# First SAGE convolution: the residual in another tile, made and stored at another point of the slot

### What does this kernel compute?

```python
def _sage_conv(x, src, dst, Wl, bl, Wr):
    msg_sum = segment_sum(x[src], dst)
    deg = segment_sum(ones, dst)
    agg = msg_sum / maximum(deg, 1.0)[:, None]
    return agg @ Wl.T + bl + x @ Wr.T
h = relu(_sage_conv(x, src, dst, W1l, b1l, W1r))
out = _sage_conv(h, src, dst, W2l, b2l, W2r)
x = layernorm(x + out)
```

### What does the change do?

The residual lies over `rest` instead of over `mean`. VectorE makes it at tick 11, after the last reader of `rest`, instead of at tick 7. SyncE stores it in the middle of the slot, ahead of the fifth store of counts and so ahead of the slot's adjacency; in slots with four groups of counts or fewer it is stored where it was. The wait for the residual's store goes from `mean` at tick 1 to `rest` at tick 8 (in the second convolution to the first `rest`).

```diff
@@ -253,7 +253,7 @@
         (x_rows, x_T, mean, h_T, rest, inv_deg, count_row), fin_end = lay(
             FIN, ("x_rows", [P, CHUNK_TILES, P], f32), ("x_T", [P, CHUNK], f32), ("mean", [P, CHUNK], f32), ("h_T", [P, CHUNK], f32),
             ("rest", [P, CHUNK], f32), ("inv_deg", [P, 2, CHUNK], f32), ("count_row", [P, 2, COUNT_UNITS * UNIT * 2 * RELATIONS], f32))
-        residual = mean
+        residual = rest
         normed_rows = h_T[:, :].rearrange("p (t f) -> p t f", f=P)
         (second_odd,), _ = lay(fin_end - 1920, ("second_odd", [P, CHUNK], f32))
         second_residual = [x_rows[:, :, :].rearrange("p t f -> p (t f)"), second_odd]
@@ -759,6 +759,12 @@
                 cols = chunk_tiles(c) * P
                 sp.dma_start(adjacency[h][:, 0:NODE_TILES, 0:cols].rearrange("p h c -> p (h c)"), adjacency_d[c]).then_inc(adjacency_in[h], 16)
 
+            def store_residual(c):
+                cols = chunk_tiles(c) * P
+                sp.wait_ge(residual_made, c + 1)
+                sp.dma_start(residual_d[:, c * CHUNK:c * CHUNK + cols], residual[:, 0:cols]).then_inc(residual_out, 16)
+
+            RESIDUAL_AT = 4
             sp.wait_ge(spilled, 48)
             for s in range(SLOTS):
 
@@ -775,6 +781,8 @@
                         sp.dma_start(x_rows[0:LAST_NODES, 0, :], a["x"][c * CHUNK:N_NODES, :]).then_inc(rows_in, 16)
                 if s < CHUNKS:
                     for n in range(groups_of(s)):
+                        if n == RESIDUAL_AT and s >= 2:
+                            store_residual(s - 2)
                         i = groups_before(s) + n
                         cols = min(COUNT_UNITS, units_of(s) - n * COUNT_UNITS) * UNIT * 2 * RELATIONS
                         first = (units_before(s) + n * COUNT_UNITS) * UNIT * 2 * RELATIONS
@@ -791,10 +799,8 @@
                     sp.dma_start(lo_d, lo_plain[:, :]).then_inc(dense_codes_out, 16)
                     sp.wait_ge(rel_kept, SPANS - FIRST_DENSE_SPAN)
                     sp.dma_start(rel_d, rel_code[:, :]).then_inc(dense_codes_out, 16)
-                if 2 <= s < CHUNKS + 2:
-                    c, cols = s - 2, chunk_tiles(s - 2) * P
-                    sp.wait_ge(residual_made, c + 1)
-                    sp.dma_start(residual_d[:, c * CHUNK:c * CHUNK + cols], residual[:, 0:cols]).then_inc(residual_out, 16)
+                if 2 <= s < CHUNKS + 2 and not (s < CHUNKS and groups_of(s) > RESIDUAL_AT):
+                    store_residual(s - 2)
                 if s == CHUNKS:
                     sp.wait_ge(counts_out[0], 16 * -(-(groups_before(CHUNKS - 1) + groups_of(CHUNKS - 1)) // 2))
                     sp.wait_ge(counts_out[1], 16 * ((groups_before(CHUNKS - 1) + groups_of(CHUNKS - 1)) // 2))
@@ -1089,28 +1095,26 @@
                     vec.wait_ge(chunk_summed, k + 1)
                     if conv == 0:
                         vec.wait_ge(degrees_inverted, c + 1)
-                        vec.wait_ge(residual_out, 16 * k)
                         inverse_of = inv_deg[:, c % 2, 0:cols]
                     else:
-                        if k == CHUNKS:
-                            vec.wait_ge(residual_out, 16 * CHUNKS)
                         vec.wait_ge(second_in[(k - CHUNKS) % 2], 32 * ((k - CHUNKS) // 2 + 1))
                         vec.wait_ge(sage_psum, k)
                         inverse_of = inv_deg[:, (k - CHUNKS) % 2, 0:cols]
                     vec.tensor_tensor(mean[:, 0:cols], bank[SUM_BANKS[k % 2]][:, 0:cols], inverse_of, ALU.mult).then_inc(averaged, 1)
                 if conv == 0:
-                    if tick == 7:
-                        vec.wait_ge(back_psum, k + 1)
-                        if k == 0:
-                            vec.wait_ge(bias_in, 16 * 7)
-                        vec.scalar_tensor_tensor(out=residual[:, 0:cols], in0=even[:, 0:cols], scalar=bias[:, 1:2], in1=x_T[:, 0:cols], op0=ALU.add, op1=ALU.add).then_inc(residual_made, 1)
                     if tick == 8:
                         vec.wait_ge(high_made, k + 1)
                         vec.wait_ge(middle_made, k)
+                        vec.wait_ge(residual_out, 16 * k)
                         vec.tensor_tensor(by_tile(rest), by_tile(odd), pieces(0), ALU.subtract).then_inc(rest_made, 1)
                     if tick == 10:
                         vec.wait_ge(middle_made, k + 1)
                         vec.tensor_tensor(pieces(2), by_tile(rest), pieces(1), ALU.subtract).then_inc(low_made, 1)
+                    if tick == 11:
+                        if k == 0:
+                            vec.wait_ge(bias_in, 16 * 7)
+                        vec.wait_ge(low_made, k + 1)
+                        vec.scalar_tensor_tensor(out=residual[:, 0:cols], in0=even[:, 0:cols], scalar=bias[:, 1:2], in1=x_T[:, 0:cols], op0=ALU.add, op1=ALU.add).then_inc(residual_made, 1)
                 else:
                     seen, n = k - CHUNKS, (k - CHUNKS) % 2
                     rows = typed_rows[:, n, 0:tiles, :]
@@ -1139,6 +1143,8 @@
                         vec.wait_ge(high_made, X1_SPLITS + seen + 1)
                         vec.wait_ge(normed, seen + 1)
                         vec.wait_ge(middle_made, X1_SPLITS + seen)
+                        if seen == 0:
+                            vec.wait_ge(residual_out, 16 * CHUNKS)
                         vec.tensor_tensor(by_tile(rest), normed_rows[:, 0:tiles, :], rows[:, :, 0:P], ALU.subtract).then_inc(rest_made, 1)
                     if tick == 17:
                         vec.wait_ge(middle_made, X1_SPLITS + seen + 1)
```

### Where does the old version spend its time?

One profiled execution on the slowest core, in us unless ns is written; L12 is line 12 of the kernel. 1 busy time (PEld: TensorE's weight loads), 2 busy tenths in 40 slices (PEclk: granted clock), 3 DMA queues, 4 the chain that ended last, 5 costly groups with the idle time before them and its releaser, 6 DMA issues. The chain is left out here.

```text
span 6204.9 us, 91554 instructions
## 1 busy us (share of the span) xinstructions
PE 4668.1 (75%) x34588; PEld 2948.8 (48%) x34588; DVE 2967.2 (48%) x7467; ACT 1295.8 (21%) x2385; POOL 3578.5 (58%) x3576
## 2 busy tenths in 40 slices
PE   2677778997666666666666557888889888989988
PEld 1455446664333333333333334555555555555555
DVE  5767665114888887787886221112222212222222
ACT  2544443001343343343343000000000000000000
POOL 5000000003777777777777766777777677777776
PEclk6788889998788887887877668999999999999999
DMA  3221222654444444444454335656555555555554
GB/s 87 108 99 72 102 102 85 231 218 155 132 141 137 131 140 137 129 140 137 121 146 133 97 95 179 195 164 195 192 172 188 162 191 161 164 166 166 168 163 124
DMA packets 428453, 903.90 MB, mean 146 GB/s; under 512 B 71170, under 2 KB 335116, under 8 KB 406124
## 3 DMA queue, kind: packets, MB, share of 16 engines
q0 software_dynamic: 169216, 348.44, 20.5%
q1 hardware_dynamic: 129028, 454.04, 20.2%
q10 hardware_dynamic: 129768, 95.53, 4.9%
HBM read 692.22 MB, written 205.05 MB: 145 GB/s over the span
## 5 line engine op out<-in xcount | busy, mean ns | idle before, releaser
L1404 POOL DMA_INDIRECT messages<-table,src_rows x2552 | 2579.4, 1011 | 863.8 <-issue 751.4
L1455 PE MATMUL couple_bank<-slices,pieces 128*128 128x384 fp8e4 x10290 | 1807.8, 333 | 0.0
L1455 PEld LDWEIGHTS couple_bank<-slices,pieces 128*128 128x128 bf16 x10290 | 1005.5, 100 | 651.6 <-issue 62.6
L1417 PE MATMUL bank<-group_hot,messages 128*128 128x120 bf16 x10476 | 794.1, 234 | 456.9 <-DMA messages<-table,src_rows 297.9
L1693 DVE TENSOR_TENSOR sums<-sums,bank 128x120 f32 x873 | 236.4, 271 | 1863.4 <-PE bank L1417 1825.5
L1404 POOL DMA_INDIRECT messages<-table,rel_rows x940 | 914.0, 972 | 341.8 <-issue 279.3
L1417 PEld LDWEIGHTS bank<-group_hot,messages 128*128 128x128 bf16 x10476 | 700.1, 107 | 673.9 <-issue 570.0
L1681 DVE TENSOR_SCALAR rel_hot<-couple_bank,rel_dense 128x490 bf16<-128x490 f32 x1344 | 952.7, 709 | 0.0
L1563 ACT CAST stage<-couple_bank 128x980 fp8e4<-128x980 f32 x672 | 655.4, 975 | 1122.4 <-PE couple_bank L1433 1121.2
L1433 PE MATMUL couple_bank<-rel_hot,lo_dense_hot 128*128 128x490 bf16 x1344 | 477.5, 444 | 461.0 <-ACT stage L1563 320.2
L1385 POOL IOTA iota_rel_i<- 128x250 int32 (+1 forms) x2 | 1.5, 778 | 1349.5 <-DMA table<-typed_rows 1349.5
(11 more groups left out here) (269 smaller groups left out, 3618.1 us busy)
## 6 DMA issues: line engine op xcount, KB each, us to landing
slices<-relations_d SPq DMA_DIRECT2D x70, 1200.0 KB
slices<-relations_d SPq DMA_DIRECT2D x70, 1152.0 KB, 5.5
adjacency_d<-adjacency SPq DMA_DIRECT2D x15, 4704.0 KB, 14.5
adjacency<-adjacency_d SPq DMA_DIRECT2D x15, 4704.0 KB, 14.9
relations_d<-stage ACTq DMA_DIRECT2D x84, 500.0 KB
messages<-table,src_rows POOLq DMA_INDIRECT x2552
relations_d<-stage ACTq DMA_DIRECT2D x84, 480.0 KB
inverse<-inverse_d SPq DMA_DIRECT2D x52, 640.0 KB, 5.9
```

What stands on the lines that cost most here:

```text
L1404: pool.indirect_dma_start(messages[:, i % MESSAGES, t, 0:ROWS[v]], None, GATHERED[v], bass.IndirectOffsetOnAxis(ap=rows[:, e:e + 1], axis= ...
L1417: mm = pe.matmul(to[:, 0:GROUP_COLS], messages[:, i % MESSAGES, t, piece * P:(piece + 1) * P], group_hot[:, i % MESSAGES, t, :], start=(t ...
L1455: mm = pe.matmul(bank[DENSE_BANKS[K % 2]][:, 0:CHUNK], pieces[M % PIECE_RING][:, tile % PIECE_TILES, piece * P:(piece + 1) * P], slice_of_ ...
```

### How long did it take before?

| | us |
|---|---|
| three runs | 6200.7, 6208.33, 6208.05 |
| median | 6208.05 |
| span of the profiled execution | 6204.9 |
| PE (matmul) busy | 4668.1 (75%) |
| DVE (VectorE) busy | 2967.2 (48%) |
| ACT (ScalarE) busy | 1295.8 (21%) |
| POOL (GpSimd) busy | 3578.5 (58%) |
| stretch 340 to 990, inside the first convolution: PE / DVE / ACT busy | 479.29 / 439.70 / 304.56 |
| the same stretch: granted TensorE clock, share of full | 0.85 |

### What happened to the run time?

The edit saved 2.5% of the run time.

| | before | after |
|---|---|---|
| median of four runs, us | 6208.19 | 6050.22 |
| lowest to highest, us | 6200.7 to 6208.98 | 6040.39 to 6052.15 |
| ratio, 95% interval | | 0.9745 (0.973 to 0.9759) |
| span of the profiled execution, us | 6204.9 | 6049.1 |
| start of the first and the last `mean` of the first convolution, us | 250.2, 1054.7 | 250.1, 889.8 |

The account below looks back on a forecast made before the run. In the first convolution VectorE and TensorE were nearly full, but stalled once a slot for the residual's store. Saving 18 us a slot less 3 to 5, net 14 to 15 times 13, about 190 us, gave 6016 us, range 5985 to 6060.

Parts of the forecast that it names:

- All 13 waits lie on the path: First convolution: VectorE's 13 waits of `mean` for the residual's store, about 12.5 us each, all go, since every engine follows.
- Each slot also gives back 5.5 us of slow clock: First convolution, after each wait: TensorE runs some microseconds at granted clock 0.50; the change recovers 5.5 us a slot.
- 3 to 5 us a slot come back as a wait for the count buffer: ScalarE in each slot: counts' stores still queue behind the adjacency, so 3 to 5 us of the gain is given back.
- Four ticks more in the last slots cost at most a few microseconds: Last slots of the first convolution: the residual comes four ticks later, costing at most a few microseconds.
- 18 us a slot: Gross gain per first-convolution slot, 55.6 us to about 37.5: 12.5 of the wait and 5.5 of the slow clock.
- 14 to 15: Net gain in us per first-convolution slot after the give-back; times 13, about 190 us.

### Why was the prediction right, and in which terms it was not?

The kernel went from 6208.19 to 6050.22 us, ratio 0.9745. The forecast was 6016 us with 5985 to 6060 as the range, and faster with a chance of 0.96. Direction, mechanism and range held; the point was 34 us too low.

**The main cause.** In the kernel before, VectorE may not write the next chunk's `mean` until the residual's store out of the same tile has landed. That 192 KB store was issued right behind the 4.7 MB store of the adjacency. It took 14.6 us to land, and VectorE stood 12.5 us in each of 13 slots (a slot is the period from one `mean` to the next), 162.2 us in all. After the change this wait is gone, and the span from the first `mean` to the last fell by 164.8 us, from 804.5 to 639.7. With the store moved ahead and nothing else changed, it lands in 1.9 us and the kernel took 6039.93 us, against 6203.31 for the kernel before on that chip; with only the tile and the tick changed, it lands in 14.5 us as before, nobody waits for it, and the kernel took 6043.02 us, against the same 6203.31. Either half alone gives the whole gain; the other half adds nothing that was measured. With the one store swapped before the adjacency at the slot's end, the kernel took 6050.86 us against 6215.16.

**"All 13 waits lie on the path": right.** The forecast had every wait on the path, because every engine follows VectorE's one-hots, and 12.5 us of wait became 12.5 us of slot (55.3 to 42.7 on average).

**"Each slot also gives back 5.5 us of slow clock": the term that failed.** I took a stretch of 26 us at full rate, in which VectorE did 61 instructions, and scaled it to the 88 of a slot: 37.5 us. That is how long VectorE is busy in a slot (37.94 us after the change), not how long a slot takes (42.8 us), and on balance nothing of the 5.5 us came. Missing was a second hole at every slot's end, hidden in the same stretch as the wait: the sum, maximum and reciprocal of the degrees keep VectorE from the next one-hots, TensorE waits 3.9 us, and its granted clock falls to the lower of its two levels, 1.2 GHz, for part of the next 4 us (0.71 in the mean). The change doesn't touch that. And where TensorE did get faster behind the old wait, the time went elsewhere: over the thirteen slots VectorE waited 22 us less for TensorE and 19 us more for ScalarE's counts. A slot of the kernel before showed the true length already: its 14th, which has no wait for the residual, took 43.1 us. Had I taken this slot for my measure, the sum would have been (55.3 - 43.1) x 13 = 159 us. With that chain cut in three and put into the next slot, a slot took 39.5 us, the granted clock stayed at 1.00, and the kernel took 5993.71 us; with the count buffer's wait gone as well a slot took 38.5 us, still 1 us over the 37.5. What one fall of the clock costs was measured with the chain moved in one piece to the next slot: about 1.6 us, an estimate from the difference between slots of 41.4 us with the fall and 39.8 without. The Trainium skill ("TensorE: Matmul & The Clock Gate", Part 1) has the clock follow how busy TensorE has lately been; here, it fell behind the 3.9 us of idleness and in three slots of four also behind 2.6 us (0.58), and did not fall where only waits up to 1.2 us were left.

**"3 to 5 us a slot come back as a wait for the count buffer": wrong for this kernel, right for its mechanism.** It measured 5.7 us in twelve waits, 0.5 each. The stores of counts do queue behind the adjacency, but the hole and the slow clock at the slot's start make ScalarE's copies of the counts so late that the buffer is nearly free when it is needed. That is an inference, but the wait came as it says: once the hole was gone, it was there with 2.8 us a slot. With the adjacency's store cut in two around two stores of counts it vanished, a slot took 38.5 us and the kernel 5969.95 us.

**The sum.** The two errors have opposite signs: 5.5 us a slot too much, and some 4 us of return that did not come. They nearly cancelled, and that the point is only 34 us off is luck to that extent. (The forecast's own terms, 18 us a slot less 3 to 5, also give 13 to 15 and not its "14 to 15".) So 14 to 15 us a slot were forecast and 12.5 measured, some 25 us over 13 slots. The other 9 us of the 34 lie in what follows the first convolution, 5150.2 us before and 5159.3 in that trace. A second set of runs of the same changed kernel gave 6039.69 against 6213.55 us, ratio 0.9729, and 5148.2 us in that part: scatter. That second gain, 173.9 us, is 9 us larger than what the first convolution gives in the traces, and no run says why.

**"Four ticks more in the last slots cost at most a few microseconds": right.** The residual is made four ticks later, and the second convolution waits for the last one. The slot from the 15th `mean` to the 16th took 31.8 us before and 30.3 after, and from the last `mean` of the first convolution to the first of the second it was 10.3 us in both.

**Another queue would not have helped.** With the residual's store given to ScalarE's queue, issued while the adjacency was in flight, it took 13.2 us and the kernel 6211.48 us, against 6203.31 before. The two queues are served a packet each in turn, but an adjacency packet holds about 37 KB and a residual packet 1.5. Each engine had nine packets of the residual to serve; four went in turn with the adjacency's last four, and the rest when the adjacency was through. Issued 3 us later still, it took 9.9 us: both times it ended just behind the adjacency.

### What carries over to other kernels?

A small transfer whose tile is wanted soon must be issued before a large one, or its tile must be one that is wanted late; here one of the two was enough, and another queue was neither, because the large transfer's packets were much larger (about 37 KB against 1.5). When you price a wait, look for a period of the same kernel that lacks it and compare whole periods. A rate at full speed times the number of instructions gives the busy time of an engine, and leaves out the next hole, which here lay inside the same idle stretch. Holes hide each other: here the residual's wait hid the inversion of the degrees, and that hid the count buffer; each fix made the next one visible, and the slot went from 55.3 us to 42.7, 39.5 and 38.5. To price a slow clock, look for the same hole with and without the fall: here 41.4 and 39.8 us a slot.

### What did the runs show of the hardware that was not expected?

Two queues shared the DMA engines by packets, not by bytes: 16 packets of about 37 KB and 16 of 1.5 KB in the same microsecond. So a 192 KB store took 13.2 us beside a 4704 KB one, hardly less than the 14.6 us behind it in one queue, and 1.9 us ahead of it.

The granted clock fell behind quite short holes of TensorE: 3.9 us of idleness were followed by 0.71 over 4 us, and 2.6 us by 0.58 over 4 us in three slots of four and by 1.00 in the fourth, behind the same matmuls. In the kernel whose slots still had waits of up to 1.2 us the clock stayed at 1.00.

A reciprocal of 128x384 in f32 took 2.55 us on VectorE, where the multiplication of the same shape for `mean` took 0.56 us.
